# One-hots laid out with sixteen edges innermost, in the counting stage and the sort of a graph network

## The diff under test

The one-hots are stored as [value, edge] in place of [edge, value], so that the sixteen edges are adjacent and one edge's one-hot is every sixteenth element. The constant that they are compared with is written out as 128 numbers, each sixteen times, and no longer has an edge dimension of step 0; the edges' numbers have their step of 0 in the middle dimension, no longer in the innermost. TensorE's four kinds of readers and VectorE's `picked` read one edge with a step of 16 elements (32 bytes). Sizes, counts of instructions and waits stay.

```diff
-            iota_b = sb(st, "iota_b", [P, P], BF16)
+            iota_b = sb(st, "iota_b", [P, P, SCAT], BF16)
...
-            one_lo = sb(st, "one_lo", [NP5, 2, 2, SCAT, P], BF16)
-            one_hi = sb(st, "one_hi", [NP5, 2, 2, SCAT, NHI], BF16)
+            one_lo = sb(st, "one_lo", [NP5, 2, 2, P, SCAT], BF16)
+            one_hi = sb(st, "one_hi", [NP5, 2, 2, NHI, SCAT], BF16)
...
                     dve.tensor_tensor(
-                        one_lo[:, h, k, :, :],
-                        iota_b[0:NP5, :].unsqueeze(1).to_broadcast([NP5, SCAT, P]),
-                        lo_b[:, k, bass.ds(col, SCAT)].unsqueeze(2).to_broadcast([NP5, SCAT, P]),
+                        one_lo[:, h, k, :, :], iota_b[0:NP5, :, :],
+                        lo_b[:, k, bass.ds(col, SCAT)].unsqueeze(1).to_broadcast([NP5, P, SCAT]),
                         ALU.is_equal)
                     last = dve.tensor_tensor(
-                        one_hi[:, h, k, :, :],
-                        iota_b[0:NP5, 0:NHI].unsqueeze(1).to_broadcast([NP5, SCAT, NHI]),
-                        hi_b[:, k, bass.ds(col, SCAT)].unsqueeze(2).to_broadcast([NP5, SCAT, NHI]),
+                        one_hi[:, h, k, :, :], iota_b[0:NP5, 0:NHI, :],
+                        hi_b[:, k, bass.ds(col, SCAT)].unsqueeze(1).to_broadcast([NP5, NHI, SCAT]),
                         ALU.is_equal)
...
-                    link(dve, dve.tensor_copy(iota_b[:, :], iota[:, :]))
+                    link(dve, dve.tensor_copy(iota_b[:, :, :], iota[:, :].unsqueeze(2).to_broadcast([P, P, SCAT])))
...
-                                    last = pe.matmul(hist[:, k, 0:NHI], one_lo[:, h, k, u, :], one_hi[:, h, k, u, :],
+                                    last = pe.matmul(hist[:, k, 0:NHI], one_lo[:, h, k, :, u], one_hi[:, h, k, :, u],
...
-                                    picked[:, v % 2, k, w, :], found[:, at:at + NHI], 1.0, one_hi[:, h, k, u, :],
+                                    picked[:, v % 2, k, w, :], found[:, at:at + NHI], 1.0, one_hi[:, h, k, :, u],
...
                                 last = pe.transpose(turned[:, v % 2, k, TSTEP * w:TSTEP * w + NP5],
-                                                    one_lo[:, h, k, u, :], ident_b[0:NP5, 0:NP5])
+                                                    one_lo[:, h, k, :, u], ident_b[0:NP5, 0:NP5])
...
-                                last = pe.matmul(count[:, NHI * k:NHI * k + NHI], one_lo[:, h, k, GC * v + w, :],
-                                                 one_hi[:, h, k, GC * v + w, :], start=False,
+                                last = pe.matmul(count[:, NHI * k:NHI * k + NHI], one_lo[:, h, k, :, GC * v + w],
+                                                 one_hi[:, h, k, :, GC * v + w], start=False,
                                                  stop=(k == 1 and w == GC - 1))
```

## What the kernel has to compute

```python
h = jnp.maximum(_layernorm(x, axis=-1), 0.0)
x = x + _L0_gnn_ref(h, W, b, src, dst)            # degree-normed sum of h[src] by dst
h = jnp.maximum(_layernorm(x, axis=-1), 0.0)
x = x + _L1_gnn_ref(h, edge_attr_16, ...)         # matrix per edge times h[dst], summed by src
h = jnp.maximum(_layernorm(x, axis=-1), 0.0)
x = x + _L2_gnn_ref(h, edge_index, 3125)          # sum of h[src] by dst
h = jnp.maximum(_layernorm(x, axis=-1), 0.0)
x = x + _L3_gnn_ref(h, ...)                       # three attention layers, softmax by dst
```

## Where the time went without the edit

| what | value |
|---|---|
| profiled execution | 11183.07 us, span 11181.3 us |
| busy over the span | PE 59%, PEld 44%, DVE 58%, ACT 20%, POOL 67% |
| counting stage, 34 to 330 us | DVE busy 268.66 of 296 us |
| most of the sort, 400 to 1640 us | DVE busy 1137.54, PE 948.29, POOL 922.78 of 1240 us |
| one_lo (L245), whole execution | x200, mean 2285 ns |
| one_hi (L250), whole execution | x200, mean 585 ns |
| what GpSimd's indirect writes of the sort (L523) waited for | issue 229.4 us, VectorE 137.7 us |

### One profiled run, no edit

How to read it: one execution, slowest core, us unless ns; L and a number is a source line. 1 busy time by engine, 2 the same in 40 slices (tenths; PEclk the granted TensorE clock), 3 DMA queues, 4 the chain that set the end, 5 groups by cost and what they waited for, 6 DMA issues and landing times. The chain is left out here.

```text
span 11181.3 us, 197857 instructions
## 1 busy us (share of the span) xinstructions
PE 6637.9 (59%) x51651; PEld 4971.7 (44%) x51651; DVE 6457.7 (58%) x16266; ACT 2228.7 (20%) x6203; POOL 7463.6 (67%) x7880
## 2 busy tenths in 40 slices
PE   1677774333499995633333555586555487555488
PEld 1677773222344443422222333475333376333377
DVE  9899995333399996733323333784333685333586
ACT  0111110000022221000001222342222242222243
POOL 0677775777566661077765777696777696777597
PEclk9755555565555556866656777897777798777798
DMA  0110101000133231000002333002333101333200
GB/s 6 10 11 10 11 10 43 12 12 12 26 72 74 72 72 60 0 13 13 13 11 76 88 88 87 25 26 51 89 88 88 38 26 37 89 89 87 53 26 22
DMA packets 844773, 485.45 MB, mean 43 GB/s; under 512 B 600231, under 2 KB 790113, under 8 KB 843712
## 3 DMA queue, kind: packets, MB, share of 16 engines
q1 hardware_dynamic: 654178, 394.71, 12.8%
q0 software_dynamic: 183392, 90.24, 5.7%
q10 hardware_dynamic: 7166, 0.08, 0.2%
HBM read 417.07 MB, written 66.42 MB: 43 GB/s over the span
## 5 line engine op out<-in xcount | busy, mean ns | idle before, releaser
L1246 POOL DMA_INDIRECT xs<-node_table,idx x2448 | 2367.6, 967 | 1070.7 <-issue 778.7
L1013 POOL DMA_INDIRECT xs<-node_table,idx x1632 | 1643.3, 1007 | 1099.2 <-ACT idx L999 592.9
L1029 PE MATMUL acc<-hot,xs 128*32 128x128 f32 x4896 | 976.0, 380 | 1665.1 <-DMA xs<-node_table,idx 1500.3
L1308 DVE SCALAR_TENSOR_TENSOR act_z<-z,act_z 128x1024 f32<-128x1024 f32 x612 | 720.8, 1219 | 1708.2 <-ACT act_z L1274 1708.2
L1539 POOL TENSOR_TENSOR peak<-alpha,xs_again 128x256 f32<-128x256 f32 x2142 | 1521.4, 748 | 219.6 <-ACT alpha L1560 213.5
L1029 PEld LDWEIGHTS acc<-hot,xs 128*32 128x32 f32 x4896 | 726.3, 156 | 1915.2 <-issue 1587.5
L1604 PE MATMUL acc<-peak 128*128 128x128 f32 x9792 | 1337.5, 288 | 195.7 <-DVE sums L1626 186.8
L1353 PE MATMUL xt<-ident,xs 128*32 128x128 f32 x4896 | 532.0, 386 | 1550.1 <-DMA xs<-node_table,idx 1354.6
L1046 DVE TENSOR_TENSOR sums<-sums,acc 32x128 f32 x2448 | 662.0, 275 | 1317.7 <-PE acc L1029 1276.0
L1604 PEld LDWEIGHTS acc<-peak 128*128 128x128 f32 x9792 | 1202.4, 192 | 326.5 <-DVE sums L1626 280.7
L523 POOL DMA_INDIRECT records_by_destination<-recd_in,row_in x800 | 1071.7, 1340 | 367.7 <-issue 229.4
(11 more groups left out here) (240 smaller groups left out, 9949.3 us busy)
## 6 DMA issues: line engine op xcount, KB each, us to landing
locb<-loc_rows SPq DMA_DIRECT2D x306, 512.0 KB
xs<-node_table,idx POOLq DMA_INDIRECT x4080, 2.4
m_locb<-loc_rows SPq DMA_DIRECT2D x102, 512.0 KB
xwin<-node_table SPq DMA_DIRECT2D x2448, 16.0 KB
gathered<-xs SPq DMA_DIRECT2D x306, 128.0 KB
xs_again<-gathered SPq DMA_DIRECT2D x306, 128.0 KB, 2.1
c_sent_in<-messages_by_source SPq DMA_DIRECT2D x4, 3366.0 KB, 22.0
m_xwin<-node_table SPq DMA_DIRECT2D x816, 16.0 KB
```

Source lines behind the costliest of these rows:

```text
L1013: pool.indirect_dma_start(out=xs[:, h, D * u:D * u + D], out_offset=None, in_=htab, in_offset=bass.IndirectOffsetOnAxis(ap=idx[:, h, u:u + ...
L1029: last = pe.matmul(acc[0:D, u // 4, P * (u % 4):P * (u % 4) + P], xs[:, h, D * u:D * u + D], hot[:, h, u, :], start=True, stop=True)
L1246: pool.indirect_dma_start(out=xs[:, h, D * u:D * u + D], out_offset=None, in_=htab, in_offset=bass.IndirectOffsetOnAxis(ap=idx[:, h, u:u + ...
```

## Expected

VectorE was taken to bound both stages. Savings of 128 us in counting and 65 us in the sort, less 2 us for the constant, gave 191 us, to 10,981 us, range 10,925 to 11,090.

## Measured

Change in run time: -2.2%.

The changed kernel took 10925.01 us (median of 4 runs, 10921.97 to 10936.46) against 11171.49 us of the kernel before: ratio 0.9783, 95% interval 0.9771 to 0.9795, that is 246.5 us less.

What follows compares the result with a forecast made beforehand.

Steps and rivals of the forecast that it cites:

- VectorE bounds both stages: Counting stage and sort: VectorE was taken as the limit, busy 91% and 92%, against TensorE's 17% and 76%.
- the rate would double: One-hots in both stages: 1.04 ns per element was to become 0.52, saving 2.57 us a half.
- The casts from which the prediction took the rate: VectorE's casts with packed operands, at 0.52 ns per element, were the source of the rate expected for the one-hots.
- the counting stage would win 128 us with TensorE hidden: Counting stage: 50 halves save 2.57 us each, 128 us, while TensorE's work stays covered.
- inside three times: Counting stage: TensorE's 0.9 us of work in a half of some 5.4 us stays hidden even at three times that.
- The term that was mis-sized: Sort: a saving of 1.3 us a half was taken, 65 us in all.
- the strided picks: Sort: the 32 `picked` of a half read a strided one-hot and may take back up to 0.5 us.
- a longer wait for `found`: Sort: TensorE, busy 22 us of a half, would make VectorE wait more for `found`; no separate size given.
- TensorE's slower turns: Sort: TensorE's strided loads may lengthen its turns; no separate size given.
- The wider constant: Once per kernel: the wider constant was to cost about 2 us.
- The strongest way to a slower end: Both stages: TensorE's 32-byte-step loads, 0.2 us more each, take over; kernel at 11,570 us; slower given 0.09.
- The bound from GpSimd: Sort: GpSimd alone needs 26.0 us of a 28.8 us half, so at most 2.8 us can go.

## Review

### Why the prediction was right, and where its sum was off

That VectorE bounds both stages was right. In the counting stage it was busy for 270.5 of 271.7 us before and for 142.2 of 144.6 us after (the 91% that the prediction read came from a window that ran past the stage). In the sort, memsets that held VectorE for 3.13 us more in each half made the half 2.86 us longer. That is the main cause of the outcome: the kernel is 246.5 us faster because VectorE makes its one-hots at 0.52 ns per element in place of 1.04, 2.5 us less for each of the 50 halves of the counting stage and the 50 of the sort, and both stages go by VectorE's own sum of time.

That the rate would double because all sixteen edges lie side by side in every operand was right: one_lo went from 2285 to 1225 ns and one_hi from 585 to 368. With the output in the new layout but the constant read with an innermost step of 0, one_lo took 2280 ns and the kernel 11170.86 us, against 11163.92 us of the kernel before measured beside it: the whole gain was gone. With one_hi alone put back in its old layout, where only the edges' numbers have an innermost step of 0, it took 580 ns. So the gain needs both: the constant written out sixteen times, and the layout in which the edges' numbers are adjacent. The casts from which the prediction took the rate have one source of 4 bytes; that two sources of 2 bytes reach the same rate did not follow from them, and it held. The Trainium skill, "VectorE: DVE Perf Modes", section "What auto-detection actually checks", asks step 1 of every 16-bit tensor, and these runs agree with it.

That the counting stage would win 128 us with TensorE hidden was right: 127.1 us. TensorE's 32 products of a half went from 1.03 to 2.22 us, inside three times, and still ended 0.6 us before the next one-hots were ready. Timelines of the counting stage, before and then after:

```profile
102.75 2.29 DVE L245 TENSOR_TENSOR one_lo<-iota_b,lo_b 125x2048 bf16<-125x2048 bf16 x1
...
102.89 1.03 PE L327 MATMUL hist<-one_hi,one_lo 125*128 125x26 bf16 x32 [4.38 <-DVE one_hi L250]
```
```profile
101.88 1.22 DVE L245 TENSOR_TENSOR one_lo<-iota_b,lo_b 125x2048 bf16<-125x2048 bf16 x1
...
102.02 2.22 PE L325 MATMUL hist<-one_hi,one_lo 125*128 125x26 bf16 x32 [0.63 <-DVE one_hi L249]
```

The term that was mis-sized is the sort's. It was put at 1.3 us a half, 65 us for 50 halves, because of the 2.57 us that VectorE saves some would be lost to the strided picks (0.5 us), some to a longer wait for `found`, some to TensorE's slower turns. It measured 2.23 us a half: 107.1 us between the first and the last transfer of the sort, and 6.4 us ahead of the first transfer, where the one-hots of three more halves are made, 113.5 us in all. The parts of a half:

- The one-hots saved 2.53 us.
- The picks took back 0.44 us, as sized. With one_hi alone put back in its old layout they returned to their old distance, 3.35 us for 32.
- The wait for `found` did not grow. There is one of 1.6 us in each half, in both kernels, and the shorter one-hots don't change it: VectorE's own picks release TensorE's turns, which release the look-up, and that chain of 5.3 us runs against VectorE's comparisons from the same start. The matmuls of a turn come every 0.105 us with strided weights as with adjacent ones. Timelines of the kernel before, and then of the kernel after:

```profile
923.91 0.36 PE L452 MATMUL keys<-ident_h,key_h 125*125 125x125 f16 x1 [2.79 <-DVE picked L404]
...
925.65 3.50 PE L466 MATMUL found<-before,lo_turned 128*125 128x26 f32 x16
...
929.20 0.19 DVE L404 SCALAR_TENSOR_TENSOR picked<-found,one_hi 125x26 f32<-125x26 f32 x1 [1.62 <-PE found L466]
```
```profile
721.05 0.37 PE L450 MATMUL keys<-ident_h,key_h 125*125 125x125 f16 x1 [2.36 <-DVE picked L402]
...
722.79 3.50 PE L464 MATMUL found<-before,lo_turned 128*125 128x26 f32 x16
...
726.33 0.20 DVE L402 SCALAR_TENSOR_TENSOR picked<-found,one_hi 125x26 f32<-125x26 f32 x1 [1.63 <-PE found L464]
```

  In both, 1.74 us of turns lie between the first matmul and the look-up, and `found` is 3.5 us.
- The last operations of a half (`finish`) were 0.12 us shorter. From start to start the copy of the edge attributes took 0.20 us less and one of the row operations 0.12 us less, but an addition took 0.17 us more. Beside which of them a transfer of GpSimd runs has changed.

The range was 10,925 to 11,090 us and the measured median is 10925.01 us, so that it fell inside by a hundredth of a microsecond is luck: 49 of the 56 us by which the forecast of 10,981 us was too slow are the sort's term. The rest, some 7 us, lies in stages without a changed instruction and within the interval of the ratio (0.0012 to either side, 13 us).

The wider constant cost 1.0 us (a cast of 1.23 us for one of 0.23), not 2. The strongest way to a slower end, TensorE slowed by weights read with a step of 32 bytes until it takes over, is half true: the products of the counting stage did become twice as long (with one_hi alone back in its old layout their busy time was still 108 us, so the weights do it), but VectorE's work covered it: TensorE did not take over.

The bound from GpSimd, 26.0 us a half, by which at most 2.8 us could go, was not one: it took the transfers at their mean of 1340 ns as fixed. That mean is 1.18 us for transfers beside which VectorE makes no one-hots, and 2.26 us for the 118 beside which it does; after the change 139 ran beside one-hots and took 1.25 us. At the mean of 1191 ns and the same 0.3 us between them GpSimd needs (952.5 + 228.4) / 50 = 23.6 us.

### What to carry to other kernels

Before a comparison of 16-bit data is called as fast as it can be, look at the innermost step of each operand: one broadcast there, in either operand, halved the rate here. Moving it to a middle dimension for the one operand, and writing the other out, gave it back. Look then at who reads the result with a long step, and ask of each whether it has idle time; here TensorE had it and VectorE's own short picks did not. Where engines share a stage, size the gain from the ledger of the engine that bounds it, wait by wait, and ask of each wait which chain sets it: it grows only if something in that chain does. Don't take another engine's mean duration as its bound before you have looked at what its long instances run beside.

### What the runs showed of the hardware that was not expected

- GpSimd's indirect transfers are stretched beside VectorE's one-hots and beside little else. In all five kernels (before, after, the new layout without the written-out constant, the changed kernel with memsets, and that with one_hi in the old layout) the transfers beside which VectorE only compared or picked, with one source in PSUM, took 1178 or 1179 ns on average and at most 1194. Those beside memsets alone took 1179, at most 1198. Every one over 1.3 us, 27 to 95 of 800, ran beside one-hots, which have two sources in SBUF. The length of the one-hots does not settle how much: beside equally short ones the transfers took 1250 ns on average in the changed kernel and 1956 with the memsets ahead, which points to where in a transfer they fall, but no run varied that alone.
- In the other direction the operations of `finish` are stretched beside transfers. Before, one of its row operations took 182 ns in the 22 halves without a transfer beside it and 428 ns in the 28 with one. The copy of the edge attributes took 290 ns where none ran and up to 524 where one did; its means were 497, 312, 293, 298 and 402 ns in the five kernels, and those of `finish` 3.72, 3.60, 3.39, 3.37 and 3.72 us. With the strided reads and the old rate `finish` was 0.33 us shorter than before, which is most of why those reads cost 7 us and not 24. Which access of a transfer has to meet which operation was not settled.
- The Trainium skill, "SBUF — State Buffer", section "Who interferes with whom", has VectorE and GpSimd share a pair of ports: copies and casts in their two-port modes contend for it, operations with two inputs in SBUF contend with a GpSimd instruction that reads SBUF, and an instruction with at most one SBUF input outside those modes does not. The numbers of the two points above fit it, but no run here took the ports apart.
- TensorE's products of 26 columns with bf16 weights at a step of 32 bytes took 2.22 us for 32 at 2.4 GHz against 1.03 us for adjacent ones; at the granted clock of 0.54 eight of them in the sort took 0.66 against 0.40 us, while the turns, with 125 columns to move for each load, kept their 0.105 us.
- A pick of 26 elements, one of them from PSUM and one read at a step of 32 bytes, is 0.014 us longer (0.44 us for 32).
